# Decoder layer on one core: the expert products of 32 tiles spread anew over transposes, threshold search and ties

### Which function is being tuned?

```python
logits = xf @ router_w + router_b            # 4096 x 16
S = softmax(logits, axis=-1)
G, idx = top_k(S.T, k)                       # k = 256 tokens for each expert
out = einsum('ekh,hd->ekd', xf[idx], expert_w) + expert_b
y = zeros((bs, h)).at[idx.reshape(-1)].add((G[..., None] * out).reshape(-1, h))
x = x + y
```

### Which lines change?

The loop over the transposes holds the products of 16 tiles rather than 20, spread so that the last is issued with tile 30. The search takes 14 tiles rather than 12: their 182 matmuls are dealt evenly over all 30 rounds (six a round, seven in two), where before six stood in each of the first 26 rounds. Two tiles, 26 matmuls, are held: nine behind the ranks of the ties, 17 behind the coefficients. ScalarE keeps their results behind its eviction of the ties, and the final adds wait for the two held tiles only when they reach them.

```diff
-        EARLY = 20
+        EARLY = 16
+        SEARCH = 14
+        HELD = EARLY + SEARCH
...
         def z_after(n):
-            return min(EARLY, max(0, (n - 5) * EARLY // (TILES - 2)))
+            return min(EARLY, max(0, (n - 5) * EARLY // (TILES - 6)))
...
-            work = [part for n in range(EARLY, TILES) for part in late(n)]
-            each = -(-len(work) // BITS)
-
-            def late_matmuls(r):
-                for n, k, x, w in work[r * each:(r + 1) * each]:
+            searched = [part for n in range(EARLY, HELD) for part in late(n)]
+            held = [part for n in range(HELD, TILES) for part in late(n)]
+            BEHIND_RANKS = 9
+
+            def late_matmuls(parts):
+                for n, k, x, w in parts:
...
             for r in range(BITS):
-                late_matmuls(r)
+                late_matmuls(searched[r * len(searched) // BITS:(r + 1) * len(searched) // BITS])
                 pe.wait_ge(s_cnt, r + 1)
...
             last.then_inc(s_rank, 1)
+            late_matmuls(held[:BEHIND_RANKS])
             pe.wait_ge(s_sel, 3)
...
             last.then_inc(s_coef, 1)
+            late_matmuls(held[BEHIND_RANKS:])
...
-            for n in range(EARLY, TILES):
+
+            def late_keep(n):
                 act.wait_ge(s_z, n + 1)
                 nc.scalar.activation(zview(n), wide(ZB[n % 2][:, :]), ACT.Copy).then_inc(s_zl, 1)
+
+            for n in range(EARLY, HELD):
+                late_keep(n)
             act.wait_ge(s_eqt, 1)
             nc.scalar.activation(eqt[:, :, :].rearrange("p i n -> p (i n)"), LG[:, :], ACT.Copy).then_inc(s_eqe, 1)
+            for n in range(HELD, TILES):
+                late_keep(n)
...
-            dve.wait_ge(s_zl, TILES - EARLY)
+            dve.wait_ge(s_zl, SEARCH)
             for n in range(TILES):
+                if n >= HELD:
+                    dve.wait_ge(s_zl, n - EARLY + 1)
                 nc.vector.scalar_tensor_tensor(wide(x2[:, n, :]), zview(n), coef[:, n // CB, n % CB:n % CB + 1], wide(x2[:, n, :]),
```

### What did one profiled run look like?

One profiled execution on the slowest core, in us unless ns is written; L12 is line 12 of the kernel. 1 busy time (PEld: TensorE's weight loads), 2 busy tenths in 40 slices (PEclk: granted clock), 3 DMA queues, 4 the chain that ended last, 5 costly groups with the idle time before them and its releaser, 6 DMA issues. The chain is left out here.

```text
span 2622.7 us, 36627 instructions
## 1 busy us (share of the span) xinstructions
PE 2512.0 (96%) x12424; PEld 1884.8 (72%) x12424; DVE 1886.5 (72%) x3982; ACT 959.9 (37%) x2434; POOL 857.4 (33%) x692
## 2 busy tenths in 40 slices
PE   7999999999999999999999999999889999998894
PEld 6788888888888888888888888888633444442673
DVE  7888887766676676767667677776777788885657
ACT  3332233322222232222223222222267777776220
POOL 3211111421121142112114211211368888887000
PEclk9999999999999999999999999999989999999897
DMA  3123323321231232123223212321366676661003
GB/s 121 65 97 112 114 81 113 101 77 65 81 109 68 81 101 77 65 81 108 70 81 101 77 65 81 105 72 73 133 206 197 226 227 210 218 214 58 21 1 128
DMA packets 170150, 280.56 MB, mean 107 GB/s; under 512 B 15088, under 2 KB 81648, under 8 KB 169968
## 3 DMA queue, kind: packets, MB, share of 16 engines
q1 hardware_dynamic: 169968, 278.23, 31.6%
HBM read 185.37 MB, written 92.27 MB: 106 GB/s over the span
## 5 line engine op out<-in xcount | busy, mean ns | idle before, releaser
L549 PE MATMUL pj<-xnt,whi 128*128 128x512 f32 x2048 | 717.4, 412 | 5.6 <-issue 3.4
L715 ACT ACTIVATE pr<-sc,nmx 128x128 f32<-128x128 f32 (+1 forms) x512 | 211.0, 417 | 997.4 <-DVE nmx L882 997.4
L437 POOL TENSOR_TENSOR qt<-rot,swp 128x512 f32<-128x512 f32 x128 | 166.0, 1297 | 1025.7 <-DVE swp L858 1025.7
L549 PEld LDWEIGHTS pj<-xnt,whi 128*128 128x128 f32 x2048 | 387.1, 189 | 86.5 <-issue 3.9
L549 PE MATMUL pj<-xnt,wlo 128*128 128x512 f32 x1024 | 399.8, 390 | 0.0
L546 PE MATMUL pj<-whi,xnt 128*128 128x512 f32 x1024 | 357.2, 410 | 1.4 <-issue 1.4
L463 POOL TENSOR_TENSOR xprt<-xprt,xprt 128x512 f32<-128x512 f32 x256 | 320.6, 1283 | 86.5 <-PE ob L636 86.5
L772 ACT ACTIVATE xprt<-pj 128x512 f32<-128x512 f32 x512 | 290.9, 595 | 147.3 <-PE pj L625 145.8
L972 DVE TENSOR_REDUCE xnmx<-sc 128x1 f32<-128x512 f32 x342 | 228.0, 682 | 67.9 <-PE sc L614 67.7
L856 DVE TENSOR_TENSOR rot<-pj,trig 128x512 f32<-128x512 f32 x256 | 176.7, 690 | 138.8 <-PE pj L549 137.7
L437 POOL TENSOR_TENSOR kt<-rot,swp 128x512 f32<-128x512 f32 x128 | 165.1, 1290 | 300.2 <-DVE swp L858 300.0
(11 more groups left out here) (181 smaller groups left out, 4273.7 us busy)
## 6 DMA issues: line engine op xcount, KB each, us to landing
xnt<-xt_scratch SPq DMA_DIRECT2D x48, 1024.0 KB, 9.3
x_scratch<-xio SPq DMA_DIRECT2D x64, 512.0 KB, 3.5
xio<-x_scratch SPq DMA_DIRECT2D x48, 512.0 KB, 4.0
qst<-sq_scratch SPq DMA_DIRECT2D x192, 128.0 KB, 2.6
kst<-sk_scratch SPq DMA_DIRECT2D x192, 128.0 KB, 2.6
raw<-in_w_all_dram SPq DMA_DIRECT2D x64, 256.0 KB, 3.1
xt_scratch<-xnt SPq DMA_DIRECT2D x16, 1024.0 KB, 8.2
sq_scratch<-qp SPq DMA_DIRECT2D x32, 512.0 KB, 3.5
```

Source lines behind the costliest of these rows:

```text
L437: nc.gpsimd.tensor_tensor(qk["QK".index(kind)][h][:, :, :].rearrange("p b n -> p (b n)"), rot[r % 2][:, :], swp[r % 2][:, :], ALU.add).the ...
L549: last = nc.tensor.matmul(bank[:, :], wpart[:, w, i * HD:(i + 1) * HD], moving, start=(k == 0), stop=(k == 3 * CB - 1))
L715: nc.scalar.activation(pr[:, a % 4, lo:hi], SC[a % 2][:, lo:hi], ACT.Exp, bias=nmx[:, a % 4, t:t + 1], accum_out=rsum[:, a % 4, t:t + 1]). ...
```

### How long did it take before?

| | |
|---|---|
| median of 3 runs | 2622.6 us (2620.1 to 2624.15) |
| profiled execution, its time / its span | 2624.4 us / 2622.7 us |
| TensorE busy in the span | 2512.0 us (96%) |
| VectorE busy in the span | 1886.5 us (72%) |
| expert matmuls in the loop (L1230), 240 | 2440 to 2537 us of the span |
| expert matmuls in the search (L1268), 156 | 2538 to 2580 us |
| search, 30 rounds | 2538 to 2587 us |
| ties, ranks, coefficients | 2587 to 2597 us |
| final adds on VectorE (L1456) | 2597 to 2618 us, last store behind them |

### Faster or slower?

Change in run time: -0.28%.

The new kernel takes 2616.0 us (median of 11 runs, 2611.9 to 2618.99), the kernel before 2621.55 us in its 11 runs (2619.69 to 2629.32). The ratio is 0.9972, with a 95% interval of 0.9962 to 0.9982: faster by 0.28%, some 7 us. (The medians lie 5.6 us apart, the means, 2622.8 and 2615.7, 7.1 us.) The profiled execution of the new kernel took 2618.99 us, with a span of 2617.3 us.

What follows compares the result with a forecast made beforehand. TensorE was taken to pace the transposes, the loop between VectorE and the count matmul the search. Terms: -6.7 + 0.3 - 2.3 - 0.3 = -9.0 us, so 2613.6 us, range 2610.5 to 2617.0.

Steps and rivals of the forecast that it cites:

- The loop: Up to the transposes of the probabilities: four expert products leave, giving 4.0 us behind the last transposes plus 2.7, -6.7 us.
- The search: Threshold search, paced by VectorE and the count matmul: 24 matmuls free in empty rounds, two rounds with a seventh, +0.3 us.
- The start of the search: At the beginning of the threshold search: an earlier start gives 0.3 us more.
- The ties: Behind the search: filled rounds keep the clock full, 2.3 us back; nine held matmuls need 2.1 of 2.37 us waiting.
- The tail: Final adds: the last 17 held matmuls run under VectorE's 20 us of adds, which reach tiles 30 and 31 last.
- The rival that would have made it slower: Handoffs pace the transposes, giving nothing; half clock puts off coefficients by 1.7 us: about 2625 us; no chance of its own.

### Why was the prediction right, and which terms of it were off?

**The main cause.** The kernel is faster because TensorE paced the loop over the transposes but not the threshold search. The loop gave up four expert products and became 7.81 us shorter (from 107.52 to 99.71 us, start of the mix to the transposes of the probabilities); the search took two of them back, 26 matmuls, for 0.24 us (47.85 to 48.09), since 24 of them went into its four empty rounds and two became a seventh in a round of six. The other two products are held: 17 of their matmuls run under the final adds, which end as long after their start as before, and nine behind the ranks are neither gain nor loss. With 18 products left in the loop, the empty rounds filled and nothing held, the mix was 4.42 us shorter than before, so the rounds carry over half of the 7.64 us; the rest came with the two held tiles. That this room is the cause is shown by a kernel with the same products in the same stretches, but dealt seven a round with the last four rounds left empty: its search took 54.23 us, 6.14 of the 7.97 us by which its mix was longer, and its time was that of the kernel before (2625.45 against 2625.64 us, ratio 1.000).

**The direction and the size.** 2613.6 us was forecast, 9.0 less than before; the ratio of 0.9972 means some 7 us, and the trace shows 7.64. What brings the gain was forecast rightly, a shorter loop and a search that takes matmuls almost for nothing, and the gain was put 1.4 to 2 us too large: two steps that concern TensorE's clock failed, at the start of the search and in the ties, 2.5 us together. That the time came out as near as it did is in part luck, since the loop gave 1.1 us more than forecast, 0.6 of it not by the change.

**The loop: forecast -6.7 us, measured -7.81.** The forecast held that three of the four products stand behind the last transposes, where they also cover handoffs, so that taking them out gives less than their length. Behind the last transposes it said 4.0 us, and 4.16 came (11.96 to 7.80), with the handoffs now bare as waits of 1.41, 0.77 and 1.59 us. Ahead of them it said 2.7 and 3.65 came. Of these, 0.62 us isn't the change's: in the first logits the clock rose earlier, in code that the change leaves alone. From the first logit rows to the last transposes, the new kernel and three variants of it with the same instructions up to there all took 75.11 to 75.14 us, the kernel before 78.15: so the change gave 3.03 us there, one product of 2.7 and one bare wait of 0.33 less.

**The search: forecast +0.3 us, measured +0.24.** The step said that a round is VectorE's loop, 1.62 us with six matmuls or none, and that only a seventh shows. At full clock that held in every trace. The size came out by two errors that cancel: a seventh was put at 0.15 us and takes 0.22 (two rounds of 1.84 us here), and the last empty round of the kernel before took 1.82 us, not 1.61, as the clock had fallen to 0.50 by then. VectorE's timeline and the table by stretches of the kernel before:

```profile
2585.40 0.75 DVE L1425 TENSOR_SCALAR_CACHE_REDUCE ew<-ew,cand 128x512 f32<-128x512 f32 x1
...
2587.22 0.75 DVE L1436 TENSOR_SCALAR_CACHE_REDUCE ew<-ew,cand 128x512 f32<-128x512 f32 x1
```

```profile
2585.00:2586.00 1.00, 0.00 (x0) 0.00 (x0) 0.92 (x3) 0.00 (x0) 0.00 (x0) 0.50 0.00 0
```

Six fit by hundredths: at a step of 0.2275 us they need 1.37 of the 1.62, and the sum with its neighbours takes nearly all of the rest.

**The start of the search: forecast -0.3 us, measured +0.87.** This step failed. The forecast gave 0.3 us for an earlier start, without a reason, and put nothing for what the handoffs laid bare do to TensorE's clock. The earlier start is there: in the kernel before, the first matmul of the search waits for VectorE to clear the loop's last product, and in the new kernel that wait is gone.

```profile
2537.91 0.47 PE L1268 MATMUL f_z<-ebp,fpick 128*128 128x512 f32 x1 [0.44 <-DVE fz L1372]
```

But behind the three waits the granted clock fell from 1.00 to 0.50 (2.4 to 1.2 GHz), the transposes of the probabilities took 1.12 us instead of 0.60, and the first sum started 3.37 us behind them, not 2.50. With six of the search's matmuls put into the last wait, the clock stayed at 1.00 and the first sum came after 2.14 us, 0.36 less than before. With 18 products in the loop, two of them still over these handoffs, the clock stayed up too and it was 2.50 us as before. The Trainium skill, in "TensorE: Matmul & The Clock Gate", section "HAM oscillation — how this bites in real kernels", tells of DMA waits between blocks of matmuls that send the array back to the low clock, so that the next block starts cold; the trace agrees for shorter waits on VectorE and ScalarE, with 0.50 granted in the first microseconds of the search.

**The ties: forecast -2.3 us, measured -0.95.** From the search's end to the first final add it was 9.49 us before (3.70 + 3.62 + 2.17) and is 8.54 now (3.04 + 4.25 + 1.25). The step that failed is the claim that filled rounds keep the clock full through the ties. It was full for the tie sums and their transposes, which gave 0.66 us, but then TensorE mostly waited and the clock fell to 0.50 by the rank matmuls. With the rounds filled to the last and nothing held, the clock fell earlier still, and the same stretch took 9.43 us. So the nine held matmuls, forecast to fit in 2.37 us of waiting, ran in part with a step of 0.43 us (2587.38 to 2588.23 is two of them) and put off the coefficients by 0.63 us; in exchange the clock was back at 1.00 for the coefficient matmuls, 0.95 us instead of 1.88. With none of them behind the ranks the first add came 0.13 us later: they are neither gain nor loss. In the kernel that filled the gap ahead of the search, the clock stayed at 1.00 through the ranks as well: the nine fitted in the wait, the coefficients started 3.11 us behind the ranks, and the stretch took 7.50 us, 1.99 less than before. So the forecast had the price of the clock about right, and not whether it stays. Why it fell in the one execution and not in the other, behind instructions that differ only in the matmuls of a round (seven or six in the last), stays open.

**The tail: forecast unchanged, and it was.** The final adds and stores took 25.99 us before and 26.00 now. The 17 matmuls behind the coefficients ended at 2595 us, long before the adds reached their tiles.

**The rival that would have made it slower** had the loop paced by VectorE and ScalarE, so that nothing came back, and the clock down in the ties all the same, with the coefficients put off by 1.7 us. Its second half came in part (0.63 us), its first not: in the loop TensorE had no wait beyond the named ones, short ones of 0.33 us, and 5.3 us at its start that the kernel before has too.

### What carries over to other kernels?

When an engine paces one stage and merely waits on a loop in the next, move its independent work there, but count the room of one turn to the last instruction: six matmuls cost nothing in a round of 1.62 us, and the seventh cost 0.21 to 0.22 us in each. A product that hides a handoff also kept TensorE's clock up here; when such a product is moved away, leave some matmuls in the gap, or the next stage may start at half clock, as it did in three of these kernels (first sum after 3.07 to 3.37 us, and 2.14 with the gap filled). Price such a move by starts in the timeline, since the busy time of TensorE didn't change by 0.1%.

### What did the runs show of the hardware?

- Behind waits of 1.41, 0.77 and 1.59 us, with 12 logit matmuls of full rate between the first two, the granted clock fell to 0.50 in all three kernels that have them; with six matmuls in the last of them it stayed at 1.00, in one trace.
- A matmul of 512 columns steps at 0.2275 us at full clock (12 in 2.73 us) and at 0.425 us at half clock. The Trainium skill, in "TensorE: Matmul & The Clock Gate", section "Wait — 56ns, not 53.3ns?", gives 426.7 ns cold and 215.7 ns warm for back-to-back matmuls of 512 columns; the trace agrees at half clock, and at full clock the measured step is 5% longer and is the one to reckon with here.
- The place of the clock's rise and fall isn't fixed to the program: the same instructions up to the last transposes took 91.59 to 92.88 us in four kernels, and the first coefficient matmul came 3.11 us behind the ranks in one kernel and 4.25 in another that order the instructions between alike. Traces of one execution each can't settle a term of less than a microsecond there.
